# Group-norm statistics aggregated pair by pair, scalar forms for one-column operations, and an unrolled loop over images

## The edit

The statistics of every two strips are aggregated as soon as both are there, into a mean and a variance, and kept as a record of three numbers (count, mean, count x variance); the 16 records of an image are aggregated at its end. Several of the small operations take another form: two-tensor products of one column become products with a scalar operand, and the widening of the group sums, a `tensor_scalar`, becomes a `tensor_reduce` over an axis of length one. The chain's next link is taken at seven places of a step, whether or not there are statistics in it, and the first is now behind the subtraction. The loop over images is unrolled on VectorE and ScalarE, and the loop over groups in which the first statistics are taken.

```diff
--- before.py
+++ after.py
@@ -101,14 +101,17 @@
         smax = sb("smax", [P, PAIRS])
         ssum = sb("ssum", [P, PAIRS])
         rinv = [sb(f"rinv{j}", [P, PAIRS]) for j in range(2)]
-        stats = sb("stats", [P, NS, CHUNKS, 6])
+        stats = sb("stats", [P, STRIPS, CHUNKS, 6])
+        pair_moments = sb("pair_moments", [P, 2])
+        pairs = sb("pairs", [P, NS // 2, 3])
         gn = sb("gn", [P, 2])
         gn_next = sb("gn_next", [P, 2])
         moments = sb("moments", [P, BLK])
         spread = sb("spread", [P, BLK])
         blocks = sb("blocks", [P, BLK])
         bsum = sb("bsum", [P, BLK // GN_GROUP])
-        bmean = sb("bmean", [P, BLK])
+        bwide = sb("bwide", [P, BLK])
         gmoments = sb("gmoments", [P, BLK])
         gspread = sb("gspread", [P, BLK])
         gvar = sb("gvar", [P, 1])
@@ -177,6 +180,8 @@
         o_copied = sem("o_copied")
         y_done = sem("y_done")
         y_added = sem("y_added")
+        pair_done = sem("pair_done")
+        pair_kept = sem("pair_kept")
         dve_step = sem("dve_step")
         block = ctx.enter_context(nc.Block())
@@ -342,51 +347,68 @@
                     yield from chain(nc.vector.tensor_scalar(newton[:, :], dst, dst, v, ALU.mult, ALU.mult), base)
                     yield from chain(nc.vector.tensor_scalar(newton[:, :], newton[:, :], -0.5, 1.5,
                                                              ALU.mult, ALU.add), base)
-                    yield from chain(nc.vector.tensor_tensor(dst, dst, newton[:, :], ALU.mult), base)
-            def group_mean(dst, src, base):
+                    yield from chain(nc.vector.tensor_scalar(dst, newton[:, :], dst, None, ALU.mult), base)
+            def group_sum(dst, src, base):
                 yield from chain(nc.vector.transpose(blocks[:, :], src[:, :]), base)
                 yield from chain(nc.vector.tensor_reduce(bsum[:, :],
                                                          blocks[:, :].rearrange("p (a b) -> p a b", b=GN_GROUP),
                                                          AX.X, ALU.add), base)
-                yield from chain(nc.vector.tensor_scalar(bmean[:, :].rearrange("p (a b) -> p a b", b=GN_GROUP),
-                                                         bsum[:, :].unsqueeze(2).to_broadcast(
-                                                             [P, BLK // GN_GROUP, GN_GROUP]),
-                                                         1.0 / GN_GROUP, None, ALU.mult), base)
-                yield from chain(nc.vector.transpose(dst[:, :], bmean[:, :]), base)
-            def take_stats(g, j, strip, chunks):
+                yield from chain(nc.vector.tensor_reduce(bwide[:, :].rearrange("p (a b) -> p a b", b=GN_GROUP),
+                                                         bsum[:, :].unsqueeze(2).unsqueeze(3).to_broadcast(
+                                                             [P, BLK // GN_GROUP, GN_GROUP, 1]),
+                                                         AX.X, ALU.add), base)
+                yield from chain(nc.vector.transpose(dst[:, :], bwide[:, :]), base)
+            def take_stats(g, j, chunks):
                 for c in chunks:
                     slot = j % STAT_RING
                     if c == 0:
                         dve.wait_ge(st_loaded[slot], 16 * (2 * (g - 1) + j // STAT_RING + 1))
-                    ins = nc.vector.bn_stats(stats[:, strip, c, :], st[slot][:, c * QCOL:(c + 1) * QCOL])
+                    ins = nc.vector.bn_stats(stats[:, j, c, :], st[slot][:, c * QCOL:(c + 1) * QCOL])
                     if c == CHUNKS - 1:
                         ins.then_inc(st_used[slot], 1)
+            def pair_has_stats(g, q):
+                for j in (2 * q, 2 * q + 1):
+                    dve.wait_ge(st_used[j % STAT_RING], 2 * (g - 1) + j // STAT_RING + 1)
+                pair_is_free(g, q)
+            def pair_is_free(g, q):
+                dve.wait_ge(pair_kept, 2 * (STRIPS // 2 * g + q) + 1)
+            def take_pair(g, t, q):
+                nc.vector.bn_aggr(pair_moments[:, :],
+                                  stats[:, 2 * q:2 * q + 2, :, :].rearrange("p s c v -> p (s c v)")).then_inc(pair_done, 1)
+                dve.wait_ge(pair_done, STRIPS // 2 * g + q + 1)
+                nc.vector.tensor_scalar(pairs[:, STRIPS // 2 * t + q, 1:2], pair_moments[:, 0:1], 1.0, None,
+                                        ALU.mult).then_inc(pair_kept, 1)
+                nc.vector.tensor_scalar(pairs[:, STRIPS // 2 * t + q, 2:3], pair_moments[:, 1:2], float(2 * COLS), None,
+                                        ALU.mult).then_inc(pair_kept, 1)
             def group_statistics(b, base):
-                for j in range(STAT_RING):
-                    dve.wait_ge(st_used[j], 2 * (TG * (b + 1) - 1))
+                dve.wait_ge(pair_kept, NS * (b + 1) + 1)
                 nc.vector.memset(spread[:, :], 0.0)
-                link(nc.vector.bn_aggr(moments[:, 0:2], stats[:, :, :, :].rearrange("p s c v -> p (s c v)")), base)
-                yield from group_mean(gmoments, moments, base)
-                yield from chain(nc.vector.tensor_tensor(newton[:, :], moments[:, 0:1], gmoments[:, 0:1],
-                                                         ALU.subtract), base)
-                yield from chain(nc.vector.tensor_tensor(spread[:, 0:1], newton[:, :], newton[:, :], ALU.mult), base)
-                yield from group_mean(gspread, spread, base)
-                yield from chain(nc.vector.scalar_tensor_tensor(gvar[:, :], gmoments[:, 1:2], GN_EPS, gspread[:, 0:1],
-                                                                ALU.add, ALU.add), base)
+                link(nc.vector.bn_aggr(moments[:, 0:2], pairs[:, :, :].rearrange("p s v -> p (s v)")), base)
+                yield from group_sum(gmoments, moments, base)
+                yield from chain(nc.vector.tensor_scalar(newton[:, :], gmoments[:, 0:1], -1.0 / GN_GROUP, moments[:, 0:1],
+                                                         ALU.mult, ALU.add), base)
+                yield from chain(nc.vector.tensor_scalar(spread[:, 0:1], newton[:, :], newton[:, :], GN_EPS,
+                                                         ALU.mult, ALU.add), base)
+                yield from group_sum(gspread, spread, base)
+                yield from chain(nc.vector.tensor_scalar(gvar[:, :], gmoments[:, 1:2], gspread[:, 0:1],
+                                                         1.0 / GN_GROUP, ALU.add, ALU.mult), base)
                 yield from reciprocal_root(root[:, :], gvar[:, :], base)
             def scale_shift(dst, signal, base):
                 yield from chain(nc.vector.tensor_copy(dst[:, 0:1], root[:, :]), base)
-                nc.vector.tensor_scalar(dst[:, 1:2], gmoments[:, 0:1], root[:, :], -1.0,
+                nc.vector.tensor_scalar(dst[:, 1:2], gmoments[:, 0:1], root[:, :], -1.0 / GN_GROUP,
                                         ALU.mult, ALU.mult).then_inc(signal, 1)
             def scores():
@@ -427,19 +449,18 @@
                 nc.vector.scalar_tensor_tensor(po, y_ps[h][:, 0:QCOL].rearrange("p (i c) -> p i c", i=WIN),
                                                bias[:, :], px, ALU.add, ALU.add).then_inc(y_added, 1)
-            def step(g, k, last=False, stat=None, between=iter(())):
+            def step(g, k, last=False, stat=None, between=iter(()), pair=None):
                 if there(k + SCORE_LEAD, last):
                     maximum(g, k + SCORE_LEAD)
-                    next(between, None)
                 if there(k + SCORE_LEAD, last):
                     below_maximum(g, k + SCORE_LEAD)
                     next(between, None)
                 if stat is not None:
-                    take_stats(*stat[:3], stat[3])
-                    next(between, None)
+                    take_stats(*stat[:2], stat[2])
+                next(between, None)
                 if stat is not None:
-                    take_stats(*stat[:3], stat[4])
-                    next(between, None)
+                    take_stats(*stat[:2], stat[3])
+                next(between, None)
                 if there(k + SCORE_LEAD, last):
                     total(g, k + SCORE_LEAD)
                     next(between, None)
@@ -449,11 +470,15 @@
                 if there(k + SCORE_LEAD, last):
                     inverse(g, k + SCORE_LEAD)
                     next(between, None)
+                if pair is not None:
+                    pair_has_stats(pair[0], pair[2])
                 if there(k + OUTPUT_LEAD, last):
                     residual(g, k + OUTPUT_LEAD, 1)
                     next(between, None)
-            def body(g, strip, last=False, between=None, late=None):
+                if pair is not None:
+                    take_pair(*pair)
+            def body(g, t, last=False, between=None, late=None):
@@ -463,7 +488,8 @@
                     if chains.get(k) is not None:
                         between = chains[k]
```

(33 more changed lines are left out.)

## What the kernel has to compute

```python
def _conv1x1(t, w):
    return jnp.einsum('bchw,oc->bohw', t, w)
...
Q = _conv1x1(xp, wq)
K = _conv1x1(xp, wk)
V = _conv1x1(xp, wv)                # 128 -> 64 channels
...
Qw, Kw, Vw = (to_win(Q), to_win(K), to_win(V))      # windows of 49 tokens
attn = jax.nn.softmax(jnp.einsum('nqc,nkc->nqk', Qw, Kw) * scale, axis=-1)
ow = jnp.einsum('nqk,nkc->nqc', attn, Vw)
...
y = _conv1x1(ow, wo)                # 64 -> 128 channels
inv = bn_gamma / jnp.sqrt(bn_var + BN_EPS)
return y * inv[None, :, None, None] + (bn_beta - bn_mean * inv)[None, :, None, None]

def _gn(v, G=32, eps=1e-5):
    g = v.reshape(B_, G, C_ // G, H_, W_)
    m = jnp.mean(g, axis=(2, 3, 4), keepdims=True)
    s = jnp.var(g, axis=(2, 3, 4), keepdims=True)
    return ((g - m) / jnp.sqrt(s + eps)).reshape(v.shape)

x = x + _L0_conv_ref(_gn(x), ...)
```

## The kernel as it stood

| | |
|---|---|
| time, median of 3 | 2284.35 us |
| the profiled execution: time, span | 2286.84 us, 2284.9 us |
| TensorE busy | 2128.2 us (93%) |
| VectorE busy | 1955.4 us (86%) |
| ScalarE busy | 2057.8 us (90%) |
| GpSimd busy | 1662.5 us (73%) |
| chain that ended last | TensorE 84%, issue 8%, GpSimd 4%, VectorE 3%, ScalarE 1% |
| HBM traffic | 267 GB/s over the span |
| one-operation entries of that chain | the aggregation, line 376: 1% of the span |

### One profiled run, no edit

How to read it: one execution, slowest core, us unless ns; L and a number is a source line. 1 busy time by engine, 2 the same in 40 slices (tenths; PEclk the granted TensorE clock), 3 DMA queues, 4 the chain that set the end, 5 groups by cost and what they waited for, 6 DMA issues and landing times.

```text
span 2284.9 us, 201784 instructions
## 1 busy us (share of the span) xinstructions
PE 2128.2 (93%) x88071; PEld 1766.8 (77%) x88071; DVE 1955.4 (86%) x4343; ACT 2057.8 (90%) x3589; POOL 1662.5 (73%) x1546
## 2 busy tenths in 40 slices
PE   0289999999999999999999999999999999999998
PEld 0268887788787887788877888778877888788886
DVE  8858899888998889889898889988899888866666
ACT  0369998999899998999989999899989999999996
POOL 1257776777777777777777777677777777777774
PEclk9989999999999999999999999999999999999998
DMA  8737776777777777777777777777777777555552
GB/s 334 289 144 286 298 295 260 275 294 295 275 287 280 295 295 267 279 296 296 294 265 283 295 293 297 264 273 295 295 266 293 271 295 295 184 197 197 197 197 113
DMA packets 110785, 611.35 MB, mean 268 GB/s; under 512 B 13088, under 2 KB 13408, under 8 KB 110688
## 3 DMA queue, kind: packets, MB, share of 16 engines
q1 hardware_dynamic: 110688, 610.42, 71.4%
HBM read 404.85 MB, written 205.52 MB: 267 GB/s over the span
## 4 chain that ended last, share of the span: by engine, by line
PE 84%; issue 8%; POOL 4%; DVE 3%; ACT 1%; SPq 0%; DVEq 0%; POOLq 0%; DMA 0%; ACTq 0%
PE qk_ps L685 23%; PE tv_ps L685 16%; PE y_ps L782 16%; PE qk_ps L766 11%; PE sc_ps L748 11%; PE tv_ps L701 8%; POOL xl L279 2%; DVE moments L376 1%; POOL xh L285 1%; POOL pnorm L292 0%; DVE stats L475 0%; DVE prob L404 0%; DVE smax L397 0%; ACT xn L592 0%; ACT qk L601 0%
## 5 line engine op out<-in xcount | busy, mean ns | idle before, releaser
L279 POOL TENSOR_TENSOR xl<-xn,xh 128x784 f16<-128x784 f32 x512 | 836.3, 1633 | 0.8 <-ACT xn L592 0.4
L292 POOL TENSOR_TENSOR pnorm<-prob,rinv 128x392 f32<-128x392 f32 x512 | 433.3, 846 | 528.1 <-DVE rinv L416 528.1
L592 ACT ACTIVATE xn<-xs,gn 128x392 f32<-128x392 f32 x856 | 631.0, 738 | 64.0 <-issue 64.0
L427 DVE SCALAR_TENSOR_TENSOR os<-y_ps,bias,xs 128x392 f32<-128x392 f32 x1024 | 611.0, 597 | 8.6 <-PE y_ps L782 8.6
L365 DVE BATCH_NORM_STATS2 stats<-st 128x392 f32 (+1 forms) x992 | 505.3, 554 | 4.4 <-DMA st<-x_dram 4.4
L285 POOL CAST xh<-xn 128x784 f16<-128x784 f32 x512 | 438.9, 857 | 80.0 <-ACT xn L592 80.0
L397 DVE TENSOR_REDUCE smax<-sc_ps 128x8 f32<-128x392 f32 x512 | 289.9, 566 | 227.7 <-PE sc_ps L748 216.1
L685 PE MATMUL tv_ps<-w_hi,xh 128*64 128x64 f16 x8192 | 445.0, 196 | 27.3 <-ACT pt L612 22.3
L782 PE MATMUL y_ps<-ot,woT 64*64 64x196 f32 x8192 | 466.6, 341 | 3.5 <-issue 3.5
L685 PEld LDWEIGHTS tv_ps<-w_hi,xh 128*64 128x64 f16 x8192 | 414.1, 113 | 60.7 <-issue 30.4
L601 ACT ACTIVATE qk<-qk_ps 128x784 f32<-128x784 f32 x512 | 421.6, 824 | 31.7 <-PE qk_ps L685 16.3
(11 more groups left out here) (79 smaller groups left out, 3185.0 us busy)
## 6 DMA issues: line engine op xcount, KB each, us to landing
xs<-x_dram SPq DMA_DIRECT2D x256, 784.0 KB, 5.3
out_dram<-os SPq DMA_DIRECT2D x256, 784.0 KB, 3.7
st<-x_dram SPq DMA_DIRECT2D x248, 784.0 KB, 6.7
id_sb<-ident_dram SPq DMA_DIRECT2D x1, 64.0 KB, 4.1
wo_sb<-wo_dram SPq DMA_DIRECT2D x2, 32.0 KB, 3.6
wq_sb<-wq_dram SPq DMA_DIRECT2D x1, 32.0 KB, 5.4
wk_sb<-wk_dram SPq DMA_DIRECT2D x1, 32.0 KB, 5.1
wv_sb<-wv_dram SPq DMA_DIRECT2D x1, 32.0 KB, 4.6
```

Of the source, the lines that this page charges most:

```text
L279: nc.gpsimd.tensor_tensor(slots(xl[j], w), windows(xn[j], w), slots(xh[j], w), ALU.subtract).then_inc(xl_ready, 1)
L292: nc.gpsimd.tensor_tensor(pnorm[n % 2][:, :, 0:TOK], prob[n % 2][:, :, :], rinv[n % 2][:, :].unsqueeze(2).to_broadcast([P, PAIRS, TOK]), A ...
L427: nc.vector.scalar_tensor_tensor(po, y_ps[h][:, 0:QCOL].rearrange("p (i c) -> p i c", i=WIN), bias[:, :], px, ALU.add, ALU.add).then_inc(y ...
L592: nc.scalar.activation(xn[j % XN_RING][:, w:w + QW, :].rearrange("p w (i j) -> p w i j", j=WIN), xs[j % STRIPS][:, :].rearrange("p (i w j) ...
```

## A guess before measuring

TensorE was taken to bound the steady part at 4.07 us a step, leaving the image boundaries to gain from. The sum was 2284 - 36 (chain) - 12 (unrolling) + 4 + 4 (pairs) = 2244 us, range 2232 to 2262 us.

## On the chip

Faster: a run takes 0.72% less time than it did.

The change makes the kernel faster, by less than half of what was forecast: 2273.39 us (median of six runs, 2266.82 to 2274.61) against 2289.12 us before (median of six, the three of the first measurement among them). The ratio is 0.9928, 95% interval 0.991 to 0.9947. The profiled executions have spans of 2284.9 us before and 2266.0 us after; the profiled execution of the kernel after took 2267.85 us, less than the median, so the traces lie 18.9 us apart and the medians 15.7 us.

The account below looks back on a forecast made before the run.

Parts of the forecast that it names:

- The failed step: Pairs in the pipeline: each adds about 0.6 us to VectorE, TensorE's waits absorb most; 0 to 10 us lost, say 4.
- The other side: Each pair costs 1.2 us, pushing ScalarE then TensorE back 0.6 us 112 times: 67 us, about 2302 us; slower's chance 0.02.
- The statistics chain: Last group of an image: shorter aggregation and no stretched operations give back 3.3 + 1.3 + 0.6 us seven times, 36 us.
- The unrolled loop over images: Where a new image begins: unrolling gives back VectorE's instruction-issue idle time, 2.1 us six times, 12 us.
- The start: Before the first image: 16 pairs add 10 us, old aggregation's 3.3 us go, some 3 us absorbed; 4 us lost.

## Looking back

### Why the prediction was wrong

**The main cause.** The forecast was 2244 us, and the kernel takes 2273.39 us, 16 us less than before instead of 40. The missing time is in the steady part. Aggregating two strips at a time, a pair, puts an aggregation and two small dependent operations into every fourth step of VectorE; I sized a pair at 0.6 us and the effect of all pairs at 4 us. In the loop over groups a pair takes 0.81 us, because the records' address depends on the loop's register: the compiled code then has an address instruction in front of each small operation, and the wait on the aggregation stands on the first of them. VectorE idles 0.21 us there, and 17.0 us ahead of the first small operations of all 128 pairs, where it is 4.4 us with fixed addresses. As its slack is 0.37 us a step, a step with a pair comes late and TensorE with it: 14 groups of 16 steps that hold neither the statistics chain nor the start of an image take 936.84 us instead of 914.34 us, which is 22.5 us. Shown by three runs, each beside a kernel before of 2285 to 2288 us: with the loop over groups unrolled the same pairs take 0.53 us each and the kernel 2239.24 us; with fixed addresses in the same loop, which keeps the records of one group of strips only and so leaves out part of the computation, 0.53 us and 2249.23 us; and with the address instructions kept but the aggregation moved ahead of a 0.57 us residual, so that the engine has work while the sequencer waits, 2241.12 us.

The Trainium skill, Perfetto Trace Analysis, Sequencer Loop, has it that engine instructions are pushed into a queue and wait for their semaphores there, while a control instruction is executed by the sequencer itself. By that rule a wait on a control instruction stops everything behind it from being prepared; the traces agree, with 0.21 us of idle time where the wait stands on the address instruction and 0.03 us where it stands on the operation.

**The failed step, as it was put:** each pair adds about 0.6 us to VectorE, TensorE's waits look loose enough to take most of the excess, 0 to 10 us over 112 pairs. The operations were sized well (0.36 us for the aggregation where 0.3 us was estimated, 0.15 us each for the small ones), and in straight code a pair of 0.52 us does cost TensorE nothing that shows: a cycle of four steps stays at 16.3 us. What I did not read from the diff is that the code is in a loop and indexes with its variable, and that a dependent chain of short operations has nothing queued to hide such instructions behind. The looseness was also less than assumed: of the 0.36 us by which the maximum comes late (residual to maximum 1.30 us instead of 0.94 us), 0.3 us reach the end of the cycle. The forecast allowed 10 us at most for all pairs; 22.5 us came in the 14 groups alone, and against the kernel with the loop over groups unrolled it is 22.0 us there, 5.2 us in the groups with the statistics chain and 3.5 us in the first groups of an image, 31 us in all.

**The other side**, that a pair costs 1.2 us, 67 us in all, and makes the kernel slower, had the right place, but more than twice the cost: looped and unrolled groups, with the same pairs, have spans of 2266.0 and 2236.6 us, so that pairs and branches in the loop cost 29.4 us and not 67 us. (The 2302 us given for that case also leave out the 4 us of the start; the sum gives 2307 us.)

**The statistics chain**, the small operations at the end of an image behind its aggregation, was forecast to give back 36 us over seven boundaries and came out at 27.0 us with the pairs as written and at 32.1 us with the groups unrolled (499.52 to 467.38 us), so the term was near. Its split was not right. I gave 3.3 us of each 5.2 us to the shorter aggregation and 1.9 us to two stretched operations that no longer wait for GpSimd, the widening of the group sums and a one-column product. With the scalar forms and the chain's new places kept and the aggregation long again, the seven groups of steps with the chain took 501.82 us, 2.3 us more than before the change: without the short aggregation they bring no gain. No run separates the forms from the places. The step did not count TensorE's clock. While the long aggregation holds VectorE, TensorE idles for 3.2 us, and its granted clock then falls to 0.50, the lower of two levels. With the stretches gone VectorE waited 1.31 to 2.32 us for TensorE's scores instead. With the short aggregation the clock stays at 1.00, and this belongs to the gain of 27.0 us. What the scalar forms bring beside the short aggregation was not tried. Nor were the stretches there at all seven boundaries: the widening took 1.50 us four times and 1.00 us twice, the product 0.79 us five times. That the stretching is contention is what the trace before suggests: as a `tensor_scalar` of 32 columns the widening took 1.50 us beside GpSimd's subtraction and 0.16 us where GpSimd was idle, and as a `tensor_reduce` it took no more than 0.19 us. The Trainium skill, SBUF — State Buffer, Who interferes with whom, says that on this chip `tensor_reduce` never contends with GpSimd for the shared ports, while a `tensor_scalar` in a two-port mode, or an instruction with two SBUF inputs, can; by that rule the widening should not stretch as a `tensor_reduce`, and the trace agrees, with 0.17 to 0.19 us for all 16. None of the chain's other small operations took over 0.28 us.

**The unrolled loop over images**, forecast at 12 us, gave 16.1 us in six groups. Its worth beside the pairs is more than that: with the loop back on both engines the kernel took 2298.29 us, ratio 1.0063, VectorE waiting 3.82 to 4.09 us at five new images. The forecast gave VectorE its gap of 2.44 us at six boundaries; it has one at five, of 2.24 to 2.44 us, and at the sixth only ScalarE has, of 2.42 us. Where TensorE's clock stayed up, at three of the six, the loss was 2.3 to 2.4 us, near the 2.1 us of the forecast. At the other three the granted clock fell to 0.50 behind the gap, and the loss was 3.8 to 5.3 us. That part was not in the forecast. The gap lies at the backward branch over an image's code and nowhere in straight code. The Trainium skill, Runtime: NRT & Kernel Launch, Instruction fetch mechanics, says that instructions are prefetched in sequence and that a branch out of the current window stalls until its target is fetched; the traces agree: at all five boundaries VectorE goes on 2.2 to 2.3 us after an 8 KB packet of an instruction queue starts.

**The start**, forecast at 4 us lost, lost 3.4 us up to the softmax maximum of the 17th step that VectorE takes. The agreement is partly luck: the five kernels with pairs in the start took from 188.2 to 195.7 us for it, with a granted clock between 0.83 and 1.00 from 150 to 180 us, and the trace after is one of the two with 1.00.

**The sum** by the traces, from before to after: +3.4 + 22.5 - 27.0 - 16.1 + 0.2 = -17.0 us, with spans 18.9 us apart; the other 1.9 us lie behind the last maximum. All terms but one were within about a third of the forecast in size, though two of them in part for another reason, the clock. The one that was not, the pairs, decided the outcome.

### What to carry to other kernels

When work is moved from a rare long operation into the steady loop, read from the profile not only how long its operations last but what stands between them: inside a hardware loop, an operand indexed with the loop's variable gets an address instruction, and a wait on the result just before it stops the sequencer as well as the operation. Put an independent long operation between producer and dependent (here 32 us for letting the aggregation and the residual change places), give the operand a fixed address, or unroll. Where two engines are both near full, the slack of a step limits what new work may cost: with 0.37 us in every step, 0.53 us more in every fourth step was made up again, 0.81 us was not. And price an idle stretch of TensorE with the slower clock behind it, not by its own length alone.

### What I had not expected of the hardware

- A backward branch's gap was longer in the kernel with the longer body: up to 2.44 us on VectorE before the change, 3.82 to 4.09 us with the pairs in it and the loop kept. Of that, 2.2 to 2.3 us in both lie behind the start of an 8 KB packet of an instruction queue. At the end of each group, a shorter way back, the step with the branch was 0.1 us longer before the change; with a pair of fixed addresses right ahead of it, VectorE idled 0.30 us for issue.
- Before the change TensorE's granted clock fell to 0.50 behind each of the seven long aggregations and behind three of the six gaps at a new image, after idle stretches of 2.1 to 3.2 us. A first group of an image took 67.6 us where the clock stayed at 1.00 and 69.1 to 70.6 us where it fell.
- The wait whose value is computed in a register cost nothing that could be seen where it stood on the operation itself (0.03 us of idle time, as with a constant).
- The aggregation costs by its length: 3.58 us for 768 numbers, 0.32 to 0.36 us for 48.
- From 150 to 180 us TensorE's granted clock lay between 0.83 and 1.00 in the seven traces, and the start of the run took 185.7 and 186.0 us in the two without pairs and 188.2 to 195.7 us in the five with them, whose work there is nearly the same.
